# Three attention stages of a decoder kernel: another order of their first steps, clears moved into the load, matmuls without use placed elsewhere

### Which function is being tuned?

```python
x = x + _L0_attn_ref(_layernorm(x), Wq, Wk, Wv, rel_table, gamma, beta)      # a0
x = x + _L0_xattn_ref(_layernorm(x), ctx_768, wq, bq, wk, bk, wv, bv, wo, bo) # x0
x = x + _L0_ffn_ref(_layernorm(x), ...)
x = x + _L1_attn_ref(_layernorm(x), w_attn, b_attn, w_proj, b_proj)           # a1
x = x + _L1_xattn_ref(_layernorm(x), ctx_768, ...)
x = x + _L1_ffn_ref(_layernorm(x), ...)

def _L0_attn_ref(x, ...):
    q, k, v = (split_heads(x @ W) for W in (Wq, Wk, Wv))      # 16 heads of 8
    attn = softmax(einsum('bhqd,bhkd->bhqk', q, k) * scale) + bias[None]
    out = einsum('bhqk,bhkd->bhqd', attn, v)
    return (out - mean) / sqrt(var + EPS) * gamma + beta
```

### Which lines change?

The first score stands right behind group 0's queries; group 0's values, `a0`'s first bias product and group 1's turn, keys, queries and values follow in steps 0 and 1. The fills ahead of the score (20) are gone; those at the start of the block are 4 instead of 16, and three stand ahead of each of group 0's turn, keys and queries instead of four ahead of each of its pieces. VectorE normalises group 1 as well as group 0. The value blocks `vb` and the second buffer of `km` are cleared, and the ones written, once by GpSimd during the load; only `a1` clears `km` again. `mean_and_rstd` has six matmuls without use beside its work on VectorE, in all six places.

```diff
--- before.py
+++ after.py
@@ -37,7 +37,8 @@
 
     PARTS = 8
     x_loaded = [sem(f"x_loaded_{c}") for c in range(PARTS)]
-    first, early, rest = sem("first_loaded"), sem("early_loaded"), sem("rest_loaded")
+    first, early, rest, cleared = sem("first_loaded"), sem("early_loaded"), sem("rest_loaded"), sem("v_cleared")
+    vb = sb["t_vb"]
     n = NT // PARTS
     with nc.Block() as block:
         @block.sync
@@ -49,6 +50,15 @@
             sp.dma_start(sb["pack_rest"][:], d["pack_rest"]).then_inc(rest, 16)
             sp.wait_ge(first, 16)
 
+        @block.gpsimd
+        def _(pool):
+            pool.memset(sb["G3"][:, 2048:4096], 0.0)
+            pool.memset(vb, 0.0).then_inc(cleared, 1)
+            pool.wait_ge(cleared, 1)
+            for i in range(2):
+                h = slice(64 * i, 64 * i + 64)
+                pool.memset(vb[h, :, :, :, :, i * VW + HD:i * VW + VW], 1.0)
+
         @block.vector
         def _(dve):
             for c in range(PARTS):
@@ -58,12 +68,19 @@
     return early, rest
 
 
-def mean_and_rstd(nc, sb, sem, name, eps):
+def mean_and_rstd(nc, sb, ps, sem, name, eps):
 
 
     s_in, s_d, s_v, s_rooted, s_inv = (sem(name + n) for n in ("_halves", "_squares", "_variance", "_rooted", "_inverted"))
     st6, mean, rstd, dif, var = (sb[n] for n in ("st6", "mean", "rstd", "dif", "var"))
+    full = sb["ident"][:].bitcast(BF16)
     with nc.Block() as block:
+        @block.tensor
+        def _(pe):
+            for _ in range(6):
+                pe.matmul(ps[7].rearrange("p (a b) -> p a b", a=2), lhsT=full[:, 0:P],
+                          rhs=full.unsqueeze(1).to_broadcast([P, 2, 2 * P]), start=True, stop=True)
+
         @block.vector
         def _(dve):
             dve.tensor_tensor(mean[:], st6[:, :, 1], st6[:, :, 4], ALU.add)
@@ -93,7 +110,7 @@
 
     cross, causal, plain = layer == "x0", layer == "a1", layer == "a0"
     S = lambda n: sem(n + "_" + layer)
-    s_zero, s_clear, s_ones, s_km_act, s_km_dve = S("km_zeroed"), S("v_cleared"), S("v_ones"), S("km_by_act"), S("km_by_dve")
+    s_zero, s_km_act, s_km_dve = S("km_zeroed"), S("km_by_act"), S("km_by_dve")
     s_norm, s_turn, s_ht = S("normed"), S("turned"), S("ht_ready")
     s_qp, s_q, s_kp, s_k, s_km = S("q_product"), S("q_ready"), S("k_product"), S("k_ready"), [S("km_even"), S("km_odd")]
     s_vp, s_v = S("v_product"), S("v_ready")
@@ -124,7 +141,7 @@
     qc = sb["G3"][:, 5120:6144].bitcast(BF16).rearrange("p (r n) -> p r n", r=4)
     tokens = lambda i: slice(512 * i, 512 * i + 512)
     bias_out = None if plain else sb["bo_" + layer]
-    FIRST, LAST, CHAIN = -6, 17 if plain else 6, NG + 7
+    FIRST, LAST, CHAIN = -1, 17 if plain else 6, NG + 7
     full = sb["ident"][:].bitcast(BF16)
     heads = lambda a: a.rearrange("p (g h k) -> p g h k", g=4, k=SEQ)
 
@@ -152,6 +169,19 @@
 
     def quad(s, lead):
         return (s + lead) // 4 if (s + lead) % 4 == 0 and 0 <= (s + lead) // 4 < NG else None
+
+    TURN, KEYS, QUERIES, VALUES, BIAS = range(5)
+    EARLY = {-1: ((TURN, 0), (KEYS, 0), (QUERIES, 0)),
+             0: ((VALUES, 0), (BIAS, 0), (TURN, 1), (KEYS, 1)) if plain else ((VALUES, 0), (TURN, 1), (KEYS, 1)),
+             1: ((QUERIES, 1), (VALUES, 1))}
+
+    def pieces(s):
+
+
+        if s in EARLY:
+            return EARLY[s]
+        return tuple((kind, quad(s, 6 - kind)) for kind in (TURN, KEYS, QUERIES, VALUES)
+                     if (quad(s, 6 - kind) or 0) >= 2)
 
     with nc.Block() as block:
         @block.tensor
@@ -190,7 +220,6 @@
             def score(t):
                 g, j = t // 4, t % 4
                 if t == 0:
-                    fill(20)
                     pe.wait_ge(s_km_act, 1)
                     pe.wait_ge(s_km_dve, 1)
                 if j == 0:
@@ -210,10 +239,8 @@
                 mm.then_inc(s_sc, 1)
 
             def front_free(s):
-                for lead, moved in ((6, s_ht), (5, s_k), (4, s_q), (3, s_v)):
-                    g = quad(s - 1, lead)
-                    if g is not None:
-                        pe.wait_ge(moved, g + 1)
+                for kind, g in pieces(s - 1):
+                    pe.wait_ge((s_ht, s_k, s_q, s_v)[kind], g + 1)
 
             def ctx_product(n, i):
                 rows = CTX if n == 0 else P
@@ -280,7 +307,7 @@
                 if t is not None:
                     turn_p(t)
                 g = quad(s, 2)
-                if plain and g is not None:
+                if plain and g:
                     mix_bias(g)
                 t = tile(s, 2)
                 if t is not None:
@@ -299,14 +326,12 @@
                         last.then_inc(s_late, 1)
                 if n in (0, 1):
                     pe.wait_ge(s_ce, NG * n + i + 1)
-                for lead, do in ((6, turn), (5, keys), (4, queries), (3, values)):
-                    g = quad(s, lead)
-                    if g is not None:
-                        if g == 0:
-                            fill(4)
-                        do(g)
-
-            fill(16)
+                for kind, g in pieces(s):
+                    if s < 0:
+                        fill(3)
+                    (turn, keys, queries, values, mix_bias)[kind](g)
+
+            fill(4)
             if not plain:
                 pe.matmul(ps[5][:, 0:P], lhsT=sb["bv_" + layer][:], rhs=sb["wo_" + layer][:], start=True, stop=True).then_inc(s_bo, 1)
             steps(program)
@@ -347,8 +372,6 @@
                 after(act, s_mix, 4 * (g - 1))
                 if plain:
                     after(act, s_mb, g - 1)
-                if g == 0:
-                    act.wait_ge(s_ones, 1)
                 for i in range(2):
                     h = slice(64 * i, 64 * i + 64)
                     into = vb[h, g % 2].rearrange("p j b c (i e) -> p (j b c) i e", e=VW)[:, :, i, 0:HD]
@@ -371,10 +394,8 @@
                 act.activation(mb[:, g % 2, :], FB[:, :], ACT.Copy).then_inc(s_mbc, 1)
 
             def program(s):
-                for lead, do in ((6, copy_ht), (5, copy_k), (4, copy_q), (3, copy_v)):
-                    g = quad(s, lead - 1)
-                    if g is not None:
-                        do(g)
+                for kind, g in pieces(s - 1):
+                    (copy_ht, copy_k, copy_q, copy_v, copy_mb)[kind](g)
                 n, i = chunk(s, 2)
                 if n in (0, 1):
                     move_ctx(n, i)
@@ -568,10 +589,13 @@
                 if n is not None:
                     ctx_scale(n)
 
-            for j in range(4):
-                ins = dve.tensor_scalar(xn[:, j, :], x[:, j, :], sb["mean"][:, j:j + 1], sb["rstd"][:, j:j + 1],
-                                        ALU.subtract, ALU.mult)
-            ins.then_inc(s_norm, 1)
+            for g in range(2):
+                after(dve, s_turn, g)
+                for j in range(4):
+                    t = 4 * g + j
+                    ins = dve.tensor_scalar(xn[:, j, :], x[:, t, :], sb["mean"][:, t:t + 1], sb["rstd"][:, t:t + 1],
+                                            ALU.subtract, ALU.mult)
+                ins.then_inc(s_norm, 1)
             dve.wait_ge(s_k, 1)
             for m in range(3):
                 ins = dve.tensor_scalar(km[:, 0, m, :], kT[:, :], sb["head_mask"][:, m:m + 1], None, ALU.mult)
@@ -581,11 +605,6 @@
                 dve.tensor_tensor(bias_out[:], ps[5][:, 0:P], bias_out[:], ALU.add).then_inc(s_boc, 1)
             if plain:
                 dve.memset(sb["eps_o"][:], 1e-3).then_inc(s_eps, 1)
-            dve.wait_ge(s_clear, 1)
-            for i in range(2):
-                h = slice(64 * i, 64 * i + 64)
-                ins = dve.memset(vb[h, :, :, :, :, i * VW + HD:i * VW + VW], 1.0)
-            ins.then_inc(s_ones, 1)
             steps(program)
 
         @block.gpsimd
@@ -629,7 +648,7 @@
                 pool.tensor_tensor(v, v, z[:, g % 2], ALU.add).then_inc(s_xo, 1)
 
             def program_o(s):
-                if 4 <= s + 9 < NT:
+                if 8 <= s + 9 < NT:
                     normalise_tile(s + 9)
                 t = tile(s, 3)
                 if t is not None:
@@ -650,8 +669,9 @@
                 v = x[:, 4 * g:4 * g + 4, :]
                 pool.tensor_tensor(v, v, bias_out[:].unsqueeze(1).to_broadcast([P, 4, DIM]), ALU.add).then_inc(s_pre, 1)
 
-            pool.memset(vb[:], 0.0).then_inc(s_clear, 1)
-            pool.memset(km[:, 1], 0.0).then_inc(s_zero, 1)
+            if causal:
+                pool.wait_ge(s_km_dve, 1)
+                pool.memset(km[:, 1], 0.0).then_inc(s_zero, 1)
             if plain:
                 for s in range(FIRST, NT + LAST):
                     program_o(s)
@@ -671,10 +691,9 @@
                     pool.partition_all_reduce(sb["amaxall"][:], sb["amax"][:], P, bass.bass_isa.ReduceOp.max).then_inc(s_call, 1)
 
             for g in range(NG):
-                if g:
+                if g >= 2:
                     normalise(g)
-                if not plain:
-                    add_bias(g)
```

(16 more changed lines are left out.)

### What does the profiler show before the change?

The page is one execution under the profiler, slowest core; times in us unless marked ns, Lnnn a source line. Parts: engine busy times, 40 slices in busy tenths (PEclk is TensorE's granted clock), DMA queues, the critical chain, the costliest instruction groups (busy, mean ns, idle before and its releaser), DMA issues. The chain is left out here.

```text
span 1630.1 us, 45466 instructions
## 1 busy us (share of the span) xinstructions
PE 1391.4 (85%) x18495; PEld 921.1 (57%) x18550; DVE 1188.8 (73%) x2492; ACT 841.0 (52%) x1460; POOL 534.2 (33%) x570
## 2 busy tenths in 40 slices
PE   3999999599999959997899999964665576899998
PEld 1677777357777743333667667741454144466665
DVE  5788888468888858983778778986356977456654
ACT  1467666345555527771665765535675275333331
POOL 2254653532322129604553545400232001322100
PEclk9999999699999979997999999965898698999999
DMA  5002210001010100000000000000000000242433
GB/s 238 18 19 60 58 20 16 1 15 21 18 21 17 20 1 1 1 1 4 14 16 18 16 15 15 15 1 1 2 3 3 0 1 1 61 113 67 106 94 92
DMA packets 25275, 49.01 MB, mean 30 GB/s; under 512 B 7280, under 2 KB 8304, under 8 KB 24432
## 3 DMA queue, kind: packets, MB, share of 16 engines
q1 hardware_dynamic: 25072, 46.14, 11.6%
HBM read 29.59 MB, written 4.72 MB: 21 GB/s over the span
## 5 line engine op out<-in xcount | busy, mean ns | idle before, releaser
L451 DVE TENSOR_REDUCE sb_ring<-banks 128x16 f32<-128x1024 f32 x192 | 234.4, 1221 | 87.0 <-PE banks L204 55.2
L361 ACT ACTIVATE sb_ring<-banks 128x1024 f32<-128x1024 f32 x192 | 196.7, 1025 | 153.5 <-PE banks L230 150.6
L454 DVE TENSOR_TENSOR sb_ring<-banks,sb_ring 128x1024 f32<-128x1024 f32 x192 | 235.1, 1225 | 6.6
L246 PE MATMUL banks<-sb_ring 128*64 128x18 f32 x6144 | 216.2, 213 | 3.3 <-DVE sb_ring L465 3.3
L246 PEld LDWEIGHTS banks<-sb_ring 128*64 128x64 f32 x6144 | 197.9, 139 | 33.4 <-issue 33.4
L230 PE MATMUL banks<-sb_pack_first,sb_ring 128*128 128x128 f32 x1536 | 209.0, 280 | 8.1 <-POOL sb_G L667 4.3
L230 PEld LDWEIGHTS banks<-sb_pack_first,sb_ring 128*128 128x128 f32 x1536 | 170.3, 142 | 52.7 <-issue 49.5
L597 POOL TENSOR_SCALAR sb_ring<-sb_x,sb_mean,sb_rstd 128x128 f32<-128x128 f32 x120 | 94.1, 796 | 213.7 <-PE banks L168 213.7
L204 PE MATMUL banks<-sb_G,sb_ring 32*64 32x256 f32 x3072 | 132.8, 401 | 12.8 <-DVE sb_ring L454 12.4
L1689 POOL TENSOR_SCALAR sb_ring<-sb_x,sb_mean,sb_rstd 128x128 f32<-128x128 f32 x56 | 44.6, 810 | 240.8 <-PE banks L1516 240.8
L667 POOL TENSOR_SCALAR sb_G<-sb_G 128x512 bf16<-128x512 f32 (+1 forms) x48 | 92.2, 1921 | 68.3 <-ACT sb_G L426 66.4
(11 more groups left out here) (254 smaller groups left out, 2724.7 us busy)
## 6 DMA issues: line engine op xcount, KB each, us to landing
sb_G<-scratch_comb SPq DMA_DIRECT2D x64, 256.0 KB, 6.8
sb_G<-sb_ring SPq DMA_DIRECT2D x720, 16.0 KB
sb_x<-in_x SPq DMA_DIRECT2D x8, 512.0 KB, 8.2
out_x<-sb_x SPq DMA_DIRECT2D x8, 512.0 KB, 8.1
sb_G<-in_ctxT SPq DMA_DIRECT2D x4, 768.0 KB, 5.3
sb_G<-in_pack_early SPq DMA_DIRECT2D x1, 2688.0 KB, 15.4
sb_pack_rest<-in_pack_rest SPq DMA_DIRECT2D x1, 2399.5 KB, 20.6
scratch_comb<-sb_ring SPq DMA_DIRECT2D x8, 64.0 KB
```

The costliest lines, as they stand in the source:

```text
L246: mm = pe.matmul(OB[h, 2 * VW * c:2 * VW * c + 2 * VW], lhsT=pt[:, t % 2, P * c + 64 * b:P * c + 64 * b + 64], rhs=vb[:, g % 2, j, b, c, : ...
L361: act.activation(pt[:, t % 2, :].rearrange("p (g n) -> p g n", g=2), sb["banks"][:, 4:6, :], ACT.Exp).then_inc(s_exp, 1)
L451: dve.tensor_reduce(out=nmx[:, t % 2, :].rearrange("p (g h) -> p g h", g=4), in_=scores, axis=AX.X, op=ALU.max).then_inc(s_max, 1)
L454: dve.tensor_tensor(heads(sx[:, t % 2, :]), scores, nmx[:, t % 2, :].rearrange("p (g h) -> p g h", g=4) .unsqueeze(3).to_broadcast([P, 4, ...
```

### How fast was the old version?

| what | us |
|---|---|
| median of three runs | 1629.8 (1628.01 to 1633.69) |
| the profiled execution's own time | 1631.93 |
| its span in the profile | 1630.1 |
| PE busy | 1391.4 (85%) |
| DVE busy | 1188.8 (73%) |
| ACT busy | 841.0 (52%) |
| POOL busy | 534.2 (33%) |

### Did it help?

| | before | after |
|---|---|---|
| median, us | 1631.1 | 1603.9 |
| lowest to highest, us | 1628.0 to 1633.7 | 1602.8 to 1606.6 |
| profiled span, us | 1630.1 | 1604.8 |

The account below looks back on a forecast made before the run. Each attention's start was taken as one chain through TensorE, ScalarE and VectorE, so time leaving it comes off the end. 9 + 11.5 + 13 - 2 = 31.5 us saved gave 1598 us, range 1588 to 1609.

Parts of the forecast that it names:

- The sum: Whole kernel: net gains 9, 11.5 and 13 us for the three attentions, less 2 us for masked keys, 31.5 us.
- its term: Net gain forecast per attention: 9 us in the first, 11.5 in the cross, 13 in the causal.
- The first score 15 us earlier: Start of each attention: first score 14.8 us earlier in the first, 16.5 in the cross, 17.5 in the causal.
- given back 6 us: First attention: group 1's pieces and bias product between first scores wait for ScalarE's copies, estimated cost 6 us.
- The causal attention: Start of the causal attention, from 772.37: first score 17.5 us earlier less 4.5 given back, net 13 us.
- The clears: First attention's start: VectorE's four normalisations fall from 4.01 to about 0.8 us once GpSimd's memsets move into the load.
- The masked keys: Group 1's 16 transfers at 624 ns, 10.0 us plus about 2 to land: score 4 may wait about 1 us per attention.
- The warm-up matmuls: Six matmuls beside mean and rstd fit beside VectorE's chain: counted 0, a microsecond or two either way.
- The way to the other side: First scores: clock falls to 1.2 GHz for about ten steps, 12 us or more lost per attention, 1640 us; slower 0.03.

### Why was the prediction right in time and wrong in its parts?

**The time.** 1598 us was forecast, 1588 to 1609, and faster; it came to 1603.9. The sum was 31.5 us and 27.1 were measured. That the time fell inside the range does not confirm the parts: one of the three attentions missed its term by 8 to 9 us, the range was 21 us wide, and 3.9 of the 25.3 us between the two profiled executions are no effect of the change. Below, "by tile 8" is the time from the start of the mean and rstd block ahead of an attention to VectorE's first operation on tile 8, behind which the kernels run alike but for the end of the first attention; a stage runs from one such block to the next.

**The main cause.** The three attentions start their steady flow earlier (6.3, 10.7 and 4.2 us by tile 8), and half of the gain in time is that 20 matmuls without use no longer stand on the path ahead of each first score. With only the 20 fills ahead of the score taken out, the kernel before went from 1630.1 to 1616.0 us. The other half has no single owner. Cutting the leading fills alone changed no time (ratio 0.9996), since the normalisation beside GpSimd's clears then held the turn; with the clears moved into the load as well it still changed none (1.0012), since the causal attention lost 6.1 us; VectorE normalising group 1 alone gave 0.2%. Yet all of these together with the 20 fills out and the six warm-up matmuls in, and the order left as it was, gave 1606.3 us, 23.8 of the 27.1. They help one another: by tile 8 of the three attentions the parts one by one sum to -17.0 us and together they gave -25.3; in the causal attention alone they sum to -1.7 and gave -7.1. Which part lifts which limit was not taken apart further.

**The first score 15 us earlier: right, and worth little by itself.** The forecast 29.3 us came as 29.58, and 16.5 and 17.5 us for the other two as 16.9 and 17.9. But the prediction priced order, fills and normalisation in one sum and did not say which of them pays. With the order put back alone the kernel took 1606.3 us (interval of the ratio 0.9836 to 0.9883) against 1603.9 (0.9806 to 0.9855): the intervals overlap, and a gain of a few us by the order is neither shown nor excluded. What it saves ahead of the score it spends between scores: steps 0 and 1 of the first attention took 14.65 us in place of 6.67. The prediction had given back 6 us there, and the profile after shows 8.0, with the granted clock at 1.2 GHz for 6.8 us. But in three other executions with this order in the first attention the clock stayed at 2.4 GHz behind the same waits for ScalarE's copies (0.78, 1.47 and 0.78 us); there the two steps took 12.20 us, 5.5 given back. The forecast of 6 was good, and the other 2.45 us are what the low clock cost when it came.

**The causal attention: the step that failed.** A net gain of 13 us was forecast, and its stage got 4.6 us shorter (4.2 by tile 8). The sum had no term for GpSimd. Ahead of this attention GpSimd has done a partition_all_reduce, and its first tensor operation afterwards starts some 7 us behind a MODIFY_POOL_CONFIG, an instruction of its queue at which the profile shows the gap begin. The memsets there ran without one. Before, two memsets stood at the start of the block and the 7 us ran under the projections. The change put the clear behind a wait for the masks, the configuration stands behind the clear in GpSimd's order, and bias add, normalisation and the quantised context came late: TensorE waited 4.75 us and ran at 1.2 GHz for 17.1 us, in the middle of the scores. With one tensor operation of 128x64 elements put at the start of the block, the stage took 321.5 us in place of 330.9, and 335.5 before: 14.0 us gained, about the 13 that were forecast. The whole kernel then took 1597.3 us.

**The clears.** VectorE's four normalisations fell from 4.01 to 1.12 us once GpSimd no longer wrote beside them (0.8 was forecast). SBUF — State Buffer, section "Who interferes with whom", in the Trainium skill, says that VectorE in a two-port mode and GpSimd share a pair of ports as an exclusive lock, and that the one that comes later is blocked. The trace agrees: in the kernel before, the first of the four operations began 0.04 us behind the first memset and ended 0.07 us behind its end, after 2.05 us; without memsets beside it, it took 0.35.

**The masked keys.** About 1 us of wait for the 16 transfers at 624 ns was expected at the score of tile 4 in each attention, and 2 us in all were taken off, where three attentions make 3. In the profile after no score waits for them: the low clock had already put off the score of tile 4 (52.17 us, 6.5 earlier than before, while the transfers start 1.3 us earlier, 39.26 in place of 40.54). In the three executions that kept 2.4 GHz in the first attention, that score waited 0.61, 0.65 and 1.15 us for the transfers, and in the cross attention of two of them 0.39 and 0.16; in the causal one never. No kernel with the old order shows such a wait. So the limit is real in the first attention, and smaller than priced: the waits sum to 0.65 to 1.3 us in each of these three traces.

**The warm-up matmuls.** Counted as 0; without them the kernel took 1604.8 us in place of 1603.9. Right, as far as the times can tell (interval of the ratio 0.9821 to 0.9890).

**The way to the other side.** The clock did fall between the first scores, but for 6.8, 6.8 and 17.1 us, not for ten steps, and in the first attention not in every execution. Where it came there, it cost 2.45 us, not 12.

**What stays open.** Of the 25.3 us between the two profiled executions, 3.9 lie at the end of the first attention, where the low clock came at another point; no kernel changed that end, and the nine others showed 229.5 to 232.0 us there against 233.5. With GpSimd normalising group 1 again, the kernel took 1609.9 us, but its profiled execution, the fastest with 1602.9, shows no such loss. One execution of each kernel was profiled, and two of the same code differed by 2.7 us by tile 8 of the first attention. Why the clock fell in one of them and not in the other is not known.

### What carries over to other kernels?

Don't price a reordering at the start of a pipeline by its first result: find the step from which both versions run alike, and compare there. Matmuls that only keep the clock up cost most of their length when the next useful one waits for nothing else (here 12.2 us by tile 8 of 16.2). When a wait is put ahead of an engine's cheap operation, look at what its queue does behind it: a change of mode that was hidden may start only then.

### What did the runs show of the hardware?

GpSimd goes back to ordinary tensor operations slowly: from the end of a partition_all_reduce to the next tensor operation 6.9 to 7.5 us passed in every place of both traces where no long wait hid it. The profile calls it issue or puts it down to another engine:

```profile
POOL sb_x L670 <- issue: 7.4, 1, 7.4
POOL sb_ring L972 <- issue: 7.1, 1, 7.1
POOL sb_wall L986 <- issue: 5.6, 1, 5.6
```

The last row is the way in: 5.6 to 6.1 us ahead of each all-reduce that followed at once on tensor operations. GPSIMD Engine Reference, "Instruction dispatch", in the Trainium skill, says that the first call to a freshly loaded kernel costs about 6 us with no instruction visible in the profile. The rows agree for the way in, and the way back costs somewhat more. A memset ran without it in both traces, and the cost is then paid by the tensor operation behind. Where no all-reduce came before, there was no such gap: at the start of the first attention, with GpSimd normalising group 1 at once, its first tensor operation started 2.0 us behind the MODIFY_POOL_CONFIG, right behind the turn that it waited for.

In the profile after, the granted clock fell at 34.5 us behind waits of TensorE of 0.78, 1.46 and 0.78 us in the first attention. In three other executions the same matmuls with the same waits kept 2.4 GHz there. In the kernel with the order put back, with the same kinds of wait ahead of the first score, the clock stayed at 2.4 GHz there and fell in the cross attention, for 10.2 us. So the fall came behind such waits, and not each time that they stood there.
